# Row attentions: GpSimd writes VectorE's part of the masks, and the 16-bit mask has two buffers

## The chip, the cores and the metric

One core of a Trainium2 chip runs the whole kernel as one program. Its engines each follow a list of instructions of their own and meet at semaphores: TensorE (PE in the profile, with its weight loads as PEld), VectorE (DVE), ScalarE (ACT), GpSimd (POOL), and SyncE (SP), which here only starts transfers between the chip's memory and SBUF. The metric is the time of one execution on the device in microseconds (us); of several executions the median counts.

## The reference

The network has eight layers over a table x of 4096 rows with 128 columns: four graph layers, which use one matrix adj of 4096x4096, and four expert layers between them. Each layer adds its result to x. Two of the graph layers are attentions over the rows of adj, and only these two matter here:

```
def _L1_gnn_ref(x, adj, W, a):                      # second graph layer, "leaky"
    Wh = x @ W
    e_src, e_dst = Wh @ a[:d_out], Wh @ a[d_out:]
    e = leaky_relu(e_src[:, None] + e_dst[None, :], 0.2)
    mask = (adj > 0) | jnp.eye(N, dtype=bool)
    alpha = softmax(where(mask, e, NEG_INF), axis=1)
    return alpha @ Wh

def _L2_gnn_ref(inputs, adj, H_v):                  # third graph layer, "scaled"
    scores = squeeze(inputs @ H_v, -1)
    mask = adj != 0.0
    logits = where(mask, adj * scores[None, :], neg)
    m = max(logits, axis=1, keepdims=True)
    e = where(mask, exp(logits - m), 0.0)
    return (e / where(s > 0, s, 1.0)) @ inputs      # s: the row sums of e
```

## The kernel before

The layers run one after the other. The two attentions share one function, row_attention_stage, called with the kind "leaky" (names in the profile begin with l1a) and "scaled" (l2a). It goes through adj in 32 tiles of 128 rows and 4096 columns in fp32, 2 MB each. A holds four of them (AB = 4, l1a_tiles and l2a_tiles in the profile); L, of the same shape, holds two (LB = 2). SyncE has loaded the first four tiles by the start of the stage; the load of tile t+4 into the place of tile t is issued when a_used says that tile t is no longer read, and landed[q] says that it is there.

For a tile, the engines do this. The line numbers are those of the kernel before.

- **Scaled, VectorE, stage_a:** it writes mask, 0 or -1e30 in 16 bits, from the tile (line 1191), multiplies the tile in place by the row of scores (line 1193), and adds mask and takes the row maxima in one instruction (line 1195, named CUSTOM_DVE_ANT_0, with a short instruction that reads the maxima out). Line 1198 makes c1, the offset for the exponential, and counts up masked. Since line 1193 overwrites the tile, the mask must be made ahead of it.
- **Scaled, ScalarE:** the exponential from A to L in two halves (line 1264), each half after masked; then a_used is counted up.
- **Leaky:** the mask lies in A itself. ScalarE turns the right half of the tile into 1 where adj is absent (find_absent, line 1250), VectorE the left half (line 1173). VectorE then clears the diagonal block (line 1176), subtracts the scaled mask from the row of scores and takes the maxima (line 1178), and makes c1 and c2 with four instructions of one element per partition (lines 1181 to 1188), the last of which counts up masked. ScalarE writes the other branch of the leaky function to L (line 1258), and VectorE merges both in stage_c, in two halves (line 1206), into A.
- **Both, TensorE and ScalarE:** TensorE turns the tile in four steps of eight blocks of 128x128 (line 1327) into PSUM, ScalarE copies each step out to PT (line 1273, with the exponential in the leaky kind), and TensorE multiplies PT with the features R (line 1342), one step behind the turning. TensorE waits for l_ready, copied and out_read; ScalarE for masked and turned.
- **Both, VectorE, stage_o:** three tiles later it divides by the row sums and adds to x (lines 1213 to 1222).

VectorE's order is stage_a of the next tile, stage_c of this one (leaky), stage_o of an older one. ScalarE's order in the leaky kind is L of the next tile, find_absent of the one after, and the four copies of this one. These orders are written out by hand in the functions called tiles. GpSimd has no work in either attention.

Elsewhere GpSimd works: in the expert layers split_low (line 280) subtracts a 16-bit part from fp32 weights and inputs, while VectorE picks the two best experts (lines 247 to 258, in top2).

Of the kernel before, what the change touches and what calls it, by code (L numbers as in the profile page):

```python
# [6 lines left out]
BF16 = mybir.dt.bfloat16  # L7
ALU = mybir.AluOpType
# [4 lines left out]
P = 128  # L13
N = 4096
T = N // P
# [1107 lines left out]
def row_attention_stage(core, kind, stream, row, own, R, tag):  # L1123
# [5 lines left out]
    with ExitStack() as mine:  # L1129
# [6 lines left out]
        if leaky:  # L1136
            off = sb("off", [P, P])
        else:
            mask = mine.enter_context(nc.sbuf_tensor(tag + "_mask", [P, N], BF16))
        a_used = [core.sem(f"{tag}a_used{i}") for i in range(AB)]  # L1140
        absent = core.sem(tag + "absent")
        masked = core.sem(tag + "masked")
        b_done = core.sem(tag + "b_done")
        l_ready = core.sem(tag + "l_ready")
        l_free = core.sem(tag + "l_free")
# [5 lines left out]
        with nc.Block() as block:  # L1151
# [8 lines left out]
            def _(dve):  # L1160
# [6 lines left out]
                def stage_a(it, q):  # L1167
                    t, l = it * AB + q, q % LB
                    a = A[:, q, :]
                    dve.wait_ge(landed[q], it * 16 + 16)  # L1170
                    if leaky:
                        dve.wait_ge(absent, t + 1)
                        nc.vector.tensor_scalar(A[:, q, 0:HALF], A[:, q, 0:HALF], 0.0, None, ALU.is_le)
                        dve.drain()
                        diag = A[:, q:q + 1, ds(t * P, P)]
                        nc.vector.tensor_tensor(diag, diag, off[:, :].unsqueeze(1), ALU.mult)
                        dve.drain()
                        nc.vector.tensor_tensor_reduce(a, row[:, :], a, 1.0 / TINY, -3.0 * BIG, ALU.subtract, ALU.max,
                                                       top[:, q:q + 1])
                        dve.drain()  # L1180
                        nc.vector.tensor_tensor(top[:, q:q + 1], top[:, q:q + 1], own[:, ds(t, 1)], ALU.add)
                        dve.drain()
                        nc.vector.scalar_tensor_tensor(c1[:, q:q + 1], top[:, q:q + 1], 0.2, top[:, q:q + 1],
                                                       ALU.mult, ALU.max)
                        dve.drain()
                        nc.vector.scalar_tensor_tensor(c2[:, q:q + 1], own[:, ds(t, 1)], 0.2, c1[:, q:q + 1],
                                                       ALU.mult, ALU.subtract)
                        nc.vector.tensor_tensor(c1[:, q:q + 1], own[:, ds(t, 1)], c1[:, q:q + 1],
                                                ALU.subtract).then_inc(masked, 1)
                    else:  # L1190
                        nc.vector.tensor_scalar(mask[:, :], a, 0.0, -BIG, ALU.is_equal, ALU.mult)
                        dve.drain()
                        nc.vector.tensor_tensor(a, a, row[:, :], ALU.mult)
                        dve.drain()
                        nc.vector.tensor_tensor_reduce(a, a, mask[:, :], 1.0, -3.0 * BIG, ALU.add, ALU.max,
                                                       top[:, q:q + 1])
                        dve.drain()
                        nc.vector.tensor_scalar(c1[:, q:q + 1], top[:, q:q + 1], -0.1 * BIG, -1.0, ALU.max,
                                                ALU.mult).then_inc(masked, 1)

# [39 lines left out]
                tiles(T // AB - 1, False, True)  # L1240
                for t in range(T - OB + 1, T):
                    stage_o(t, t % OB)

            @block.scalar
            def _(act):
# [979 lines left out]
```

## Time and profile before

| what | us |
|---|---|
| median of 3 runs | 5324.31 (5321.32 to 5331.34) |
| the profiled execution | 5320.63 |
| its span, first to last instruction | 5318.9 |
| leaky attention (l1a) | about 684 to 1127 |
| scaled attention (l2a) | about 3976 to 4402 |

Over the span TensorE is busy for 85%, VectorE 64%, ScalarE 55% and GpSimd 22%. A busy share is a mean over stages with different limits, so a change inside one stage has to be read from that stage: from the order of time of one tile, and from what each engine waits for. In the rows below, a row of the order of time has the start in us from the span's beginning, the duration in us, the engine, the line, the operation, what it writes and reads, how many instructions are merged, and in brackets the idle time ahead of it with the work that ended it.

### The profile page before, as it was taken

To read this page: it belongs to the slowest core of one execution; us is meant where nothing else is said; L and a number is where in the kernel's file an instruction comes from. 1 tells how busy PE (TensorE), PEld (TensorE's weight loads), DVE (VectorE), ACT (ScalarE), POOL (GpSimd) and SP (SyncE) were. 2 spreads that over 40 slices of the span, in tenths; PEclk is the share of its full clock that TensorE was granted. 3 is DMA by queue.
4 is the path that set the end of the run, shared out by engine and by line. 5 is a ranking of instruction groups with operands and counts; after the bars stand their busy time and mean duration, and the time that the engine had idled before them with its cause. 6 is when DMAs were issued, how large, how long until landed. Compare 5 with 4: busy or idle time off the path is not lost. (4 is left out here: it accounts for less than half of the span.)

```text
span 5318.9 us, 81992 instructions
## 1 busy us (share of the span) xinstructions
PE 4528.3 (85%) x29008; PEld 2599.3 (49%) x29008; DVE 3393.2 (64%) x5356; ACT 2905.2 (55%) x4561; POOL 1149.5 (22%) x1980
## 2 busy tenths in 40 slices
PE   7778878858999989999999998888949886785998
PEld 3666668843333333333333333333318884574665
DVE  8875578846666366664566645555439995787554
ACT  6644467745556646655555554444536564464555
POOL 6100000013311232121422214432110000002555
PEclk9989989979999989999899988999969998897999
DMA  2750134400000000000000000000014430292000
GB/s 88 268 194 0 64 111 152 153 30 1 1 1 1 1 1 1 1 1 1 1 1 1 1 1 1 1 1 1 1 64 172 160 110 12 104 335 98 0 0 16
DMA packets 33686, 285.76 MB, mean 54 GB/s; under 512 B 5989, under 2 KB 14069, under 8 KB 16810
## 3 DMA queue, kind: packets, MB, share of 16 engines
q1 hardware_dynamic: 33450, 282.82, 14.5%
q8 instruction: 123, 2.02, 0.2%
q14 instruction: 113, 0.93, 0.1%
HBM read 280.71 MB, written 2.10 MB: 53 GB/s over the span
## 5 line engine op out<-in xcount | busy, mean ns | idle before, releaser
L2060 DVE TENSOR_REDUCE l1f_pm<-banks 128x1 f32<-128x512 f32 (+3 forms) x2304 | 1365.9, 641 | 760.7 <-PE banks L1727 483.6
L1869 ACT ACTIVATE l1f_PT<-banks 128x512 f32<-128x512 f32 (+3 forms) x2304 | 1135.1, 564 | 860.7 <-PE banks L1753 650.5
L1769 PE MATMUL banks<-l1f_PT,l1f_V 128*64 128x512 f32 (+3 forms) x4608 | 1059.1, 581 | 0.0
L1727 PE MATMUL banks<-l1f_kT,l1f_qT 96*128 96x512 f16 (+3 forms) x2304 | 813.7, 389 | 30.1 <-DVE l1f_pm L2060 27.4
L1753 PE MATMUL banks<-l1f_qT,l1f_kT 99*128 99x512 f16 (+3 forms) x2304 | 701.6, 371 | 22.3 <-ACT l1f_PT L1869 19.3
L1769 PEld LDWEIGHTS banks<-l1f_PT,l1f_V 128*64 128x64 f32 x4608 | 285.1, 138 | 503.3 <-issue 251.6
L1727 PEld LDWEIGHTS banks<-l1f_kT,l1f_qT 96*128 96x128 f16 x2304 | 229.3, 101 | 504.9 <-DVE l1f_pm L2060 290.7
L1753 PEld LDWEIGHTS banks<-l1f_qT,l1f_kT 99*128 99x128 f16 x2304 | 217.5, 99 | 312.2 <-ACT l1f_PT L1869 178.4
L1342 PE MATMUL banks<-l1g_R,l1a_PT 128*128 128x129 f32 x2048 | 260.7, 281 | 32.4 <-ACT l1a_PT L1273 22.9
L1342 PE MATMUL banks<-l2g_R,l2a_PT 128*128 128x129 f32 x2048 | 258.1, 279 | 30.9 <-ACT l2a_PT L1273 26.6
L1342 PEld LDWEIGHTS banks<-l1g_R,l1a_PT 128*128 128x128 f32 x2048 | 243.6, 195 | 47.0 <-ACT l1a_PT L1273 30.1
L1342 PEld LDWEIGHTS banks<-l2g_R,l2a_PT 128*128 128x128 f32 x2048 | 241.4, 193 | 44.1 <-ACT l2a_PT L1273 37.7
L607 POOL TENSOR_TENSOR l3e_halves<-l3e_hid,l3e_halves 128x512 f16<-128x512 f32 (+1 forms) x192 | 221.4, 1155 | 179.4 <-ACT l3e_halves L556 161.8
L1937 POOL TENSOR_TENSOR l1f_m<-l1f_nm,l1f_zero 128x4 f16<-128x4 f32 x128 | 27.4, 214 | 951.9 <-DVEq L2065 948.9
L620 DVE SCALAR_TENSOR_TENSOR l3e_hid<-banks,l3e_sil 128x512 f32<-128x512 f32 (+1 forms) x192 | 132.5, 690 | 124.1 <-ACT l3e_sil L595 124.1
L872 PE MATMUL banks<-l0a_Rs,l0a_high 128*128 128x258 f16 x1024 | 177.6, 275 | 38.8 <-DVE l0a_low L896 38.8
L872 PE MATMUL banks<-l3a_Rs,l3a_high 128*128 128x256 f16 x1024 | 175.6, 275 | 37.2 <-DVE l3a_low L896 37.2
L595 ACT ACTIVATE l3e_sil<-banks 128x512 f32<-128x512 f32 (+1 forms) x192 | 114.3, 595 | 169.4 <-PE banks L286 169.4
L1273 ACT ACTIVATE l1a_PT<-banks 128x1024 f32<-128x1024 f32 x128 | 127.6, 1020 | 132.6 <-PE banks L1327 132.6
L1931 POOL TENSOR_TENSOR l1f_qT<-l1f_rest,l1f_qT 32x512 f16<-32x512 f32 x128 | 147.0, 1149 | 219.0 <-ACT l1f_rest L1854 213.5
L224 PE MATMUL banks<-ident,x_normed 128*128 128x128 f32 x256 | 47.1, 370 | 167.6 <-DVE x_normed L193 167.6
L1273 ACT ACTIVATE l2a_PT<-banks 128x1024 f32<-128x1024 f32 x128 | 128.6, 1019 | 111.1 <-PE banks L1327 104.0
(423 smaller groups left out, 7973.7 us busy)
## 6 DMA issues: line engine op xcount, KB each, us to landing
l0a_tiles<-adjT_dram SPq DMA_DIRECT2D x32, 2048.0 KB, 8.3
l1a_tiles<-adj_dram SPq DMA_DIRECT2D x32, 2048.0 KB, 8.0
l2a_tiles<-adj_dram SPq DMA_DIRECT2D x32, 2048.0 KB, 8.0
l3a_tiles<-adjT_dram SPq DMA_DIRECT2D x32, 2048.0 KB, 8.2
l3f_w<-L_ffn_w_dram SPq DMA_DIRECT2D x2, 1364.0 KB
out_dram<-x_nat SPq DMA_DIRECT2D x1, 2048.0 KB, 8.8
l2f_w<-L_ffn_expert_w_dram SPq DMA_DIRECT2D x3, 384.0 KB, 5.0
l0f_w<-L_ffn_W_dram SPq DMA_DIRECT2D x1, 1024.0 KB, 5.4
```

Source lines behind the costliest of these rows:

```text
L595: nc.scalar.activation(sil[0:m, c, :], core.psum[c][0:m, :], ACT.Silu, scale=1.0 / WEIGHT_UNIT).then_inc(silued, 1)
L607: nc.gpsimd.tensor_tensor(halves[0:m, b, c, 1, :], hid[0:m, b, c, :], halves[0:m, b, c, 0, :], ALU.subtract).then_inc(split, 1)
L620: nc.vector.scalar_tensor_tensor(hid[0:m, s % 2, c, :], core.psum[C + c][0:m, :], 1.0 / WEIGHT_UNIT, sil[0:m, c, :], ALU.mult, ALU.mult).t ...
L872: last = nc.tensor.matmul(core.psum[q % 2][:, 0:2 * width], high[:, q % S, block_j], Rs[:, j, :, :].rearrange("p k w -> p (k w)"), start=( ...
L1273: nc.scalar.activation(PT[:, 2 * b:2 * b + 2, :], core.banks[:, 2 * (b % 2):2 * (b % 2) + 2, :], ACT.Exp if leaky else ACT.Copy).then_inc( ...
L1342: last = nc.tensor.matmul(core.psum[4 + q % OB][:, 0:D + 1], PT[:, j // GT, j % GT * P:(j % GT + 1) * P], R[:, j, :], start=(j == 0), stop ...
L1727: last = nc.tensor.matmul(bank[:, 0:width], h.qT[0:STACK, u // QS % QBUFS, e, r * P:(r + 1) * P], h.kT[0:STACK, n % 2, c * GW:c * GW + wid ...
L1753: last = nc.tensor.matmul(bank[:, lo:GW], h.kT[:, n % 2, j * P:(j + 1) * P], h.qT[:, w // 2 % QBUFS, e + ee, lo:GW], start=True, stop=not ...
L1769: last = nc.tensor.matmul(core.psum[OUT][ee * VW:(ee + 1) * VW, lo:GW], h.V[:, n % 2, j, :], h.PT[:, k % SLOTS, ee, lo:GW], start=(j == 0) ...
L1869: nc.scalar.activation(h.PT[:, k % SLOTS, ee, lo:GW], core.psum[b % SCORE_BANKS][:, lo:GW], ACT.Exp, scale=ROOT).then_inc(s["exped"], 1)
L1931: nc.gpsimd.tensor_tensor(dst, h.rest[lo:lo + HD, sch.rank[x] % 2, :], dst, ALU.subtract)
L2060: nc.vector.tensor_reduce(h.pm[:, r, c:c + 1], ring_bank(x)[:, 0:width], AX.X, ALU.max).then_inc(s["m_read"], 1)
```

## The change

GpSimd takes over the part of the masks that VectorE made. In the scaled kind it writes the whole 16-bit mask, which now has two buffers, one for even and one for odd tiles; a new semaphore mask_free says that VectorE's reduction has read a buffer, and starts at 2. In the leaky kind it overwrites the left half of the tile in A with 0 or 1. A new semaphore found says that the mask of a tile is made; VectorE waits for it at the head of stage_a. GpSimd waits for the tile's load, and in the scaled kind for mask_free. All else stays.

```diff
--- before.py
+++ after.py
@@ -1136,10 +1136,12 @@
         if leaky:
             off = sb("off", [P, P])
         else:
-            mask = mine.enter_context(nc.sbuf_tensor(tag + "_mask", [P, N], BF16))
+            mask = mine.enter_context(nc.sbuf_tensor(tag + "_mask", [P, LB, N], BF16))
         a_used = [core.sem(f"{tag}a_used{i}") for i in range(AB)]
         absent = core.sem(tag + "absent")
         masked = core.sem(tag + "masked")
+        found = core.sem(tag + "found")
+        mask_free = core.sem(tag + "mask_free")
         b_done = core.sem(tag + "b_done")
         l_ready = core.sem(tag + "l_ready")
         l_free = core.sem(tag + "l_free")
@@ -1168,10 +1170,9 @@
                     t, l = it * AB + q, q % LB
                     a = A[:, q, :]
                     dve.wait_ge(landed[q], it * 16 + 16)
+                    dve.wait_ge(found, t + 1)
                     if leaky:
                         dve.wait_ge(absent, t + 1)
-                        nc.vector.tensor_scalar(A[:, q, 0:HALF], A[:, q, 0:HALF], 0.0, None, ALU.is_le)
-                        dve.drain()
                         diag = A[:, q:q + 1, ds(t * P, P)]
                         nc.vector.tensor_tensor(diag, diag, off[:, :].unsqueeze(1), ALU.mult)
                         dve.drain()
@@ -1188,13 +1189,11 @@
                         nc.vector.tensor_tensor(c1[:, q:q + 1], own[:, ds(t, 1)], c1[:, q:q + 1],
                                                 ALU.subtract).then_inc(masked, 1)
                     else:
-                        nc.vector.tensor_scalar(mask[:, :], a, 0.0, -BIG, ALU.is_equal, ALU.mult)
-                        dve.drain()
                         nc.vector.tensor_tensor(a, a, row[:, :], ALU.mult)
                         dve.drain()
-                        nc.vector.tensor_tensor_reduce(a, a, mask[:, :], 1.0, -3.0 * BIG, ALU.add, ALU.max,
+                        nc.vector.tensor_tensor_reduce(a, a, mask[:, l, :], 1.0, -3.0 * BIG, ALU.add, ALU.max,
                                                        top[:, q:q + 1])
-                        dve.drain()
+                        dve.drain().then_inc(mask_free, 1)
                         nc.vector.tensor_scalar(c1[:, q:q + 1], top[:, q:q + 1], -0.1 * BIG, -1.0, ALU.max,
                                                 ALU.mult).then_inc(masked, 1)
 
@@ -1240,6 +1239,21 @@
                 tiles(T // AB - 1, False, True)
                 for t in range(T - OB + 1, T):
                     stage_o(t, t % OB)
+
+            @block.gpsimd
+            def _(pool):
+                if not leaky:
+                    pool.sem_inc(mask_free, LB)
+                for t in range(T):
+                    q = t % AB
+                    pool.wait_ge(landed[q], t // AB * 16 + 16)
+                    if leaky:
+                        nc.gpsimd.tensor_scalar(A[:, q, 0:HALF], A[:, q, 0:HALF], 0.0, None,
+                                                ALU.is_le).then_inc(found, 1)
+                    else:
+                        pool.wait_ge(mask_free, t + 1)
+                        nc.gpsimd.tensor_scalar(mask[:, q % LB, :], A[:, q, :], 0.0, -BIG, ALU.is_equal,
+                                                ALU.mult).then_inc(found, 1)
 
             @block.scalar
             def _(act):
```

VectorE's list for one tile of the scaled kind in the steady loop, where the output step follows the scale factor (l2a_tiles is A, l2a_c is c1, l2a_den the row sums; ISA with l2a_top is the reduction). Before:

```order
L1191 TENSOR_SCALAR l2a_mask<-l2a_tiles 128x4096
L1193 TENSOR_TENSOR l2a_tiles<-l2a_tiles,x_normedT 128x4096
L1195 ISA l2a_tiles,l2a_top<-l2a_tiles,l2a_mask 128x4096
L1195 ISA l2a_top 128x1
L1198 TENSOR_SCALAR l2a_c<-l2a_top 128x1
L1211 REGISTER_ALU
L1215 TENSOR_SCALAR l2a_den<-banks 128x1
L1217 TENSOR_TENSOR l2a_den<-l2a_den,banks 128x1
L1219 RECIPROCAL l2a_den<-l2a_den 128x1
L1222 ISA
L1222 SCALAR_TENSOR_TENSOR x_nat<-banks,l2a_den,x_nat 128x128
L1191 TENSOR_SCALAR l2a_mask<-l2a_tiles 128x4096
```

and now:

```order
L1192 TENSOR_TENSOR l2a_tiles<-l2a_tiles,x_normedT 128x4096
L1194 ISA l2a_tiles,l2a_top<-l2a_tiles,l2a_mask 128x4096
L1194 ISA l2a_top 128x1
L1197 TENSOR_SCALAR l2a_c<-l2a_top 128x1
L1210 REGISTER_ALU
L1214 TENSOR_SCALAR l2a_den<-banks 128x1
L1216 TENSOR_TENSOR l2a_den<-l2a_den,banks 128x1
L1218 RECIPROCAL l2a_den<-l2a_den 128x1
L1221 ISA
L1221 SCALAR_TENSOR_TENSOR x_nat<-banks,l2a_den,x_nat 128x128
L1173 REGISTER_ALU
L1192 TENSOR_TENSOR l2a_tiles<-l2a_tiles,x_normedT 128x4096
```

The mask is gone from the list, and the product follows the output step directly, behind the wait for found.

VectorE's list for one tile at the start of the leaky kind (l1a_off clears the diagonal, x_normedT holds the row of scores, l1a_c are c1 and c2). Before:

```order
L1173 TENSOR_SCALAR l1a_tiles<-l1a_tiles 128x2048
L1176 TENSOR_TENSOR l1a_tiles<-l1a_tiles,l1a_off 128x128
L1178 ISA l1a_tiles,l1a_top<-x_normedT,l1a_tiles 128x4096
L1178 ISA l1a_top 128x1
L1181 TENSOR_TENSOR l1a_top<-l1a_top,l1g_own 128x1
L1183 SCALAR_TENSOR_TENSOR l1a_c<-l1a_top 128x1
L1186 SCALAR_TENSOR_TENSOR l1a_c<-l1g_own,l1a_c 128x1
L1188 TENSOR_TENSOR l1a_c<-l1g_own,l1a_c 128x1
L1206 SCALAR_TENSOR_TENSOR l1a_tiles<-l1a_tiles,l1a_c,l1a_L 128x2048 x2
```

and now:

```order
L1177 TENSOR_TENSOR l1a_tiles<-l1a_tiles,l1a_off 128x128
L1179 ISA l1a_tiles,l1a_top<-x_normedT,l1a_tiles 128x4096
L1179 ISA l1a_top 128x1
L1182 TENSOR_TENSOR l1a_top<-l1a_top,l1g_own 128x1
L1184 SCALAR_TENSOR_TENSOR l1a_c<-l1a_top 128x1
L1187 SCALAR_TENSOR_TENSOR l1a_c<-l1g_own,l1a_c 128x1
L1189 TENSOR_TENSOR l1a_c<-l1g_own,l1a_c 128x1
L1205 SCALAR_TENSOR_TENSOR l1a_tiles<-l1a_tiles,l1a_c,l1a_L 128x2048 x2
```

The half mask has left the list, and the diagonal block is the first instruction of stage_a.

GpSimd's list around the leaky kind now (l1g_R is the ones column of the features, the branches are the borders of program parts):

```order
L1389 MEMSET l1g_R 128x32
L1386 UNCONDITIONAL_BRANCH
L1243 UNCONDITIONAL_BRANCH
L1251 TENSOR_SCALAR l1a_tiles<-l1a_tiles 128x2048 x32
L1153 UNCONDITIONAL_BRANCH
```

All 32 half masks stand one after the other with nothing between them; in the scaled kind 32 masks of 128x4096 stand in the same way. Before, GpSimd's list had no instruction there.

## Rows read from the trace of the kernel before

**Rows 1.** Busy us (instructions) by engine; TensorE clock; DMA share; GB/s: both stages.

```profile
684.00:1127.00 443.00, 376.76 (x3068) 353.04 (x3069) 360.26 (x378) 303.61 (x197) 0.00 (x0) 0.97 0.37 133
3976.00:4402.00 426.00, 367.97 (x3072) 348.77 (x3072) 386.19 (x288) 251.11 (x193) 0.00 (x0) 0.97 0.38 138
```

**Rows 2.** Order of time, scaled attention, VectorE, one tile.

```profile
4101.97 4.42 DVE L1193 TENSOR_TENSOR l2a_tiles<-l2a_tiles,x_normedT 128x4096 f32<-128x4096 f32 x1
...
4110.86 0.08 DVE L1195 DVE_READ_ACCUMULATOR2_ANT l2a_top<- 128x1 f32 x1
...
4112.37 2.29 DVE L1191 TENSOR_SCALAR l2a_mask<-l2a_tiles 128x4096 bf16<-128x4096 f32 x1
```

**Rows 3.** Order of time, scaled attention, VectorE: the first and the last mask.

```profile
3976.07 2.29 DVE L1191 TENSOR_SCALAR l2a_mask<-l2a_tiles 128x4096 bf16<-128x4096 f32 x1 [5.84 <-PEq L1434]
...
4370.48 2.29 DVE L1191 TENSOR_SCALAR l2a_mask<-l2a_tiles 128x4096 bf16<-128x4096 f32 x1
```

**Rows 4.** Order of time, leaky attention, one tile.

```profile
836.48 1.94 ACT L1273 ACTIVATE l1a_PT<-banks 128x1024 f32<-128x1024 f32 x2
836.61 1.23 DVE L1173 TENSOR_SCALAR l1a_tiles<-l1a_tiles 128x2048 f32<-128x2048 f32 x1 [0.76 <-ACT l1a_tiles L1250]
...
837.55 2.05 PE L1342 MATMUL banks<-l1g_R,l1a_PT 128*128 128x129 f32 x16 [0.19 <-ACT l1a_PT L1273]
...
838.41 4.42 DVE L1178 CUSTOM_DVE_ANT_0 l1a_tiles<-x_normedT,l1a_tiles 128x4096 f32<-128x4096 f32 x1
...
843.18 1.02 ACT L1273 ACTIVATE l1a_PT<-banks 128x1024 f32<-128x1024 f32 x1 [1.64 <-PE banks L1327]
...
843.57 0.15 DVE L1188 TENSOR_TENSOR l1a_c<-l1g_own,l1a_c 128x1 f32<-128x1 f32 x1
...
844.10 3.70 ACT L1258 ACTIVATE l1a_L<-l1a_tiles,l1a_c 128x4096 f32<-128x4096 f32 x1
...
847.70 1.90 ACT L1250 ACTIVATE l1a_tiles<-l1a_tiles 128x2048 f32<-128x2048 f32 x1
...
849.50 1.93 ACT L1273 ACTIVATE l1a_PT<-banks 128x1024 f32<-128x1024 f32 x2
```

**Rows 5.** GpSimd by line: shapes, count | busy us, mean ns | idle before it.

```profile
L280 POOL TENSOR_TENSOR l3f_xs<-x_normedT,l3f_xs 128x4096 f16<-128x4096 f32 x1 | 8.0, 7959 | 418.5 <-ACT l3f_xs L273 418.5
...
L1973 POOL TENSOR_SCALAR l1f_scale<-l1f_sums 128x4 f32<-128x4 f32 x32 | 6.3, 197 | 5.6 <-issue 5.6
...
L2001 POOL TENSOR_SCALAR l1f_yscale<-l1f_ysum 128x16 f32<-128x16 f32 x8 | 1.7, 211 | 1.3 <-issue 1.3
...
L99 POOL TENSOR_SCALAR_AFFINE_SELECT ident<-ident 128x128 f32<-128x128 f32 x1 | 0.3, 292 | 0.2 <-POOL ident L96 0.2
```

**Rows 6.** Order of time, the last expert layer's gates: VectorE beside GpSimd.

```profile
4877.47 0.43 DVE L251 TENSOR_TENSOR l3gate_cand<-l3gate_cand,l3gate_order 128x256 f32<-128x256 f32 x1
...
4878.24 7.96 POOL L280 TENSOR_TENSOR l3f_xs<-x_normedT,l3f_xs 128x4096 f16<-128x4096 f32 x1 [418.49 <-ACT l3f_xs L273]
4878.47 8.02 DVE L255 TENSOR_TENSOR l3gate_hot<-l3gate_cand,l3gate_pick 128x256 f32<-128x256 f32 x1
...
4891.66 5.53 POOL L280 TENSOR_TENSOR l3f_w3s<-l3f_w,l3f_w3s 128x2728 f16<-128x2728 f32 x1
...
4892.06 0.42 DVE L247 TENSOR_REDUCE l3gate_second<-l3gate_rest 128x32 f32<-128x256 f32 x1
```

**Rows 7.** Order of time, SyncE's queue; the page's transfers (KB each, us to landing).

```profile
843.42 0.33 SPq L130 DMA_DIRECT2D l1a_tiles<-adj_dram  x1
...
l1a_tiles<-adj_dram SPq DMA_DIRECT2D x32, 2048.0 KB, 8.0
```

**Rows 8.** Order of time, start of the leaky attention.

```profile
675.62 3.71 ACT L1250 ACTIVATE l1a_tiles<-l1a_tiles 128x2048 f32<-128x2048 f32 x2 [0.35 <-PEq L1372]
...
691.62 0.15 DVE L1188 TENSOR_TENSOR l1a_c<-l1g_own,l1a_c 128x1 f32<-128x1 f32 x1
```

## The prediction

> **What bounds the kernel now.** The change touches two stages only, the row attentions, so the first view is the table of busy time in the two stretches in which they run [rows 1]: 443 us for the leaky one (l1a), 426 us for the scaled one (l2a), 32 tiles of 128 rows each. GpSimd (POOL) does nothing in either. VectorE (DVE) is busy for 386.19 of 426 us in l2a, the most of any engine there; in l1a TensorE leads with 376.76 of 443 us, and VectorE has 360.26. A share of busy time doesn't say who is waited for, so I then followed one tile of each stage in the order of time.
>
> In l2a [rows 2] VectorE runs its whole list without a gap: the product from 4101.97, the reduction, which ends at 4110.86 + 0.08 = 4110.94, a few short instructions, and the next tile's mask (2.29 us) at 4112.37. So 8.97 us pass from the product's start to the reduction's end, and 10.40 us to the next mask. The mask and the drain behind it make it a tile of about 12.8 us. From the first mask at 3976.07 to the last at 4370.48 there are 31 intervals and 394.4 us [rows 3], 12.72 us each. VectorE sets the pace in l2a.
>
> In l1a [rows 4] it doesn't, though it looks nearly as busy. ScalarE's order for a tile is: two copies out of PSUM (836.48), a third and a fourth as TensorE delivers them (the fourth at 843.18, after 1.64 us of waiting for TensorE), then the activation that writes L (844.10, 3.70 us), then its own half of the next mask (847.70, 1.90 us), and the next tile's copies at 849.50. From 836.48 to 849.50 are 13.02 us, and every step in them waits for ScalarE or TensorE. In between, TensorE's product at 837.55 waits for the first copy, so the loop runs through both. VectorE has waited 0.76 us for ScalarE when it starts its half of the mask at 836.61, and it hands over its result at 843.57 + 0.15 = 843.72, 0.38 us before ScalarE gets to it at 844.10. **The mask on VectorE is on the path that sets the end in l2a, and not in l1a.**
>
> **What is removed.** In l2a 32 masks of 2.29 us with their drains; the product can start 2.37 us earlier in each tile (12.77 to 10.40 us). In l1a 32 half masks of 1.23 us with drain and pause; from 836.61 to the reduction at 838.41 are 1.80 us, of which the next step, the diagonal block, keeps about 0.40, so 1.40 us go. In l1a they only lengthen the lead of VectorE over ScalarE, from 0.38 to 1.78 us. The gain there is zero: ScalarE's and TensorE's loop of 13.02 us is late next, as it was before.
>
> **What is added: how long is one mask on GpSimd?** No row shows it, so I bound it. The same operation stands in the trace with tiny tiles: 197 ns for 4 elements and 211 ns for 16 [rows 5], which is 14/12 = 1.17 ns per further element. The nearest larger one-input instruction is the affine select of 128 elements, 292 ns; from 211 at 16 that is 81/112 = 0.72 ns per element. The far end is the two-input subtraction of 128x4096, 7.96 us, 1.94 ns per element. With a fixed 0.2 us a mask of 4096 elements then takes 3.15 us at the lowest, 4.98 us by the operation's own slope, 7.96 us at the most. I take the middle of the two one-input slopes, 0.95 ns: **P = 4.1 us** for l2a and, with 2048 elements, **H = 2.15 us** for l1a.
>
> **What the mask collides with.** This is the main point, and the trace shows it in another layer [rows 6]. A VectorE product of 256 elements with two operands in SBUF takes 0.43 us at 4877.47. The like one at 4878.47, issued 0.23 us after GpSimd began its 7.96 us subtraction, takes 8.02 us: it finishes 0.29 us after GpSimd does. A reduction with one operand, at 4892.06, takes 0.42 us in the midst of GpSimd's next instruction. So a VectorE instruction with two SBUF operands doesn't run beside a GpSimd instruction that reads SBUF; it stands until that one is done. In both attentions VectorE's long instructions are of this kind (the product with row and the reduction with mask in l2a; the reduction with row and the merge with L in l1a). The mask isn't hidden: it is put in series again, at GpSimd's speed.
>
> **l2a, summed.** mask has two buffers, so GpSimd's mask of tile t+2 is released by the end of the reduction of tile t, always at the same place. Queued behind it on VectorE are the one-element scale factor and the output step, 1.43 us in all (10.40 - 8.97), which have at most one SBUF operand and run beside it; then comes the product of t+1, which stands until the mask is done. GpSimd's start comes about 0.1 us after the release, and the product held in [rows 6] ended as if begun 0.13 us before GpSimd's end (4878.47 + 8.02 - 0.42 against 4886.20); I let these cancel. A tile is then 8.97 + P, as long as this is over 10.40: 13.07 us. Thirty intervals are like this; the last has no mask left ahead of it. 30 x 13.07 + 10.40 = 402.5 against 394.4, so +8.1 us. At the start two masks are released at once and both run ahead of the first product: 2 x 4.1 = 8.2 where 2.37 stood, +5.8 us. Together **+13.9 us**. The pace breaks even near P = 3.8.
>
> **l1a, summed.** Here GpSimd waits for the tile's load alone. The load of four tiles ahead is issued at 843.42 and lands some 8.0 us later [rows 7], at about 851.4. In the changed kernel VectorE's reduction then runs (it starts some 1.4 us earlier than now, at about 850.1 in that tile, and takes 4.42 us [rows 4]), so GpSimd waits for its end and goes in ahead of the four tiny instructions behind it, the first of which adds two SBUF operands. What ScalarE waits for comes H later, with 1.78 us of lead to pay it from: 2.15 - 1.78 = 0.37 us a tile, 30 times, +11 us. At the start all four tiles have been loaded, and the four half masks alternate with the first tile's instructions: 675.62 + 4 x 2.15, and some 5.4 us of own work for each of the first two tiles, put the second hand-over at 695.0, against 691.62 + 0.15 = 691.8 now [rows 8]: +3 us. Together **+14 us**.
>
> SBUF takes the second buffer, no DMA is moved, and SP's queue waits for ScalarE and TensorE as before.
>
> The sum is +28 us on the profiled execution's own 5320.63 us: **5349 us**. The median of the runs, 5324.31, is 3.7 us above that execution, and I leave this difference in the range.
>
> **Rivals.** *GpSimd is as slow with one operand as with two*, P = 7.96, H = 4.1: l2a 30 x 16.93 + 10.40 - 394.4 = +124, and +13.5 at the start; l1a 30 x 2.32 = +70, and +11. That gives 5539 us. For it speaks that it is the only long row of GpSimd's arithmetic; against it that an instruction with one operand reads half as much. *GpSimd runs at the pace of the affine select*, P = 3.15, H = 1.67: l2a -20.4 and +3.9, l1a 0 and +1, so 5305 us; any P from 3.3 to 3.7 ends within 10 us of now. For it speaks that the affine select also compares, and reads and writes as much per element. The Trainium skill's "GPSIMD Engine Reference", in its section on engine selection, says that GpSimd does one-input work at roughly one element a cycle, which with its 1.2 GHz would make P 3.4 us, an estimate, and the time about 5317 us. No row here shows that pace for this operation; the 1.17 ns slope is against it, the 0.72 ns slope for it. *The port isn't held*: the block in [rows 6] is between two instructions with two operands each, and a GpSimd instruction with one operand might let VectorE through. Then VectorE's tile in l2a falls to 10.40, and TensorE's 367.97/32 = 11.5 us [rows 1] becomes the pace: 31 x 11.5 = 356.5 against 394.4, -38 us, 5283 us. It would decide from the point where VectorE's product keeps its 4.42 us while a mask runs. Nothing in the trace speaks for it but that the pair isn't shown.
>
> **How the numbers follow.** A measurement of this kernel can't tell a change below about 0.2%, 10.6 us. The forecast, P from 3.75 to 5.5 (5331 to about 5420 us), has 0.34; the fast GpSimd, P below 3.75, has 0.33, of which 0.10 ends below 5310; the slow GpSimd has 0.26; the free port 0.07. So faster 0.17, same 0.23, slower 0.60. Beyond P = 4 each further microsecond of P costs some 49 us (32 in l2a, 15 and 2 in l1a). The range of 5300 to 5500 reaches up to P = 7.2; it leaves out the free port and the upper part of the slow case, about 0.19.
>
> **What would show it.** Right: in l2a the product's row takes P + some 3 us where it took 4.42, the reduction stays at 4.42, and tiles follow each other at 8.97 + P; in l1a the reduction stays at 4.42 and the tiny instruction after it takes about H; ScalarE begins to wait for VectorE before its write of L, by H - 1.78. Wrong, if the product keeps 4.42 us beside a mask; if in l1a the half mask falls into another place, such as the merge with L, where nobody waits for it; or if P lies outside 3.15 to 7.96 us.

## The result, and the profile after

The changed kernel takes 5635.55 us (5634.04 to 5638.22), against 5323.06 us (5321.32 to 5331.34) for the kernel before beside it: 1.0585 times as long, 95% interval 1.0572 to 1.0598. The profiled execution's span is 5634.8 us, 315.9 more than the 5318.9 of before. The forecast of 5349 us had the direction, but not the size, and the range ended at 5500.

The loss by stage, between instructions that both programs have: up to the leaky attention +0.6 us, the leaky attention **+57.7**, the expert layer behind it, which nobody touched, **+7.2**, the scaled attention **+253.5**, all behind that -3.1. The +7.2 are no clear effect of the change: in the nine traces that have the leaky attention of before, that expert layer takes between 2834.1 and 2847.4 us, and here it takes 2844.8. The stretches of the two attentions, in the columns of [rows 1]:

```profile
676.00:1192.00 516.00, 395.92 (x3072) 374.73 (x3072) 424.20 (x353) 310.42 (x199) 231.77 (x43) 0.90 0.31 114
4041.00:4719.00 678.00, 421.96 (x3064) 406.76 (x3065) 622.43 (x252) 252.56 (x193) 447.32 (x32) 0.81 0.24 87
```

VectorE looks busier in the scaled stage, 622 us where [rows 1] has 386, although its masks are gone. Most of this is standing, that is an instruction which has been issued but gets no further; the profile counts it as busy. The stage waits for VectorE: ScalarE spends 280.1 us waiting for c1. TensorE's granted clock is lower too, 0.81 of full speed in this stage and 0.90 in the leaky one, where [rows 1] has 0.97 in both. In the leaky stage, where TensorE is part of the loop, it is busy for 396 us in place of 377 with about as many matmuls; what that adds to the loss there wasn't separated. The page's groups of GpSimd's masks and VectorE's product:

```profile
L1255 POOL TENSOR_SCALAR l2a_mask<-l2a_tiles 128x4096 bf16<-128x4096 f32 x32 | 447.3, 13979 | 201.5 <-DVEq L1196 192.6
...
L1192 DVE TENSOR_TENSOR l2a_tiles<-l2a_tiles,x_normedT 128x4096 f32<-128x4096 f32 x32 | 451.9, 14122 | 27.7 <-POOL l2a_mask L1255 20.0
...
L1251 POOL TENSOR_SCALAR l1a_tiles<-l1a_tiles 128x2048 f32<-128x2048 f32 x32 | 227.6, 7114 | 276.6 <-DMA l1a_tiles<-adj_dram 239.2
```

**One mask of 4096 elements is 13.98 us on GpSimd.** The product, 4.42 us in [rows 2], now has a mean of 14.12. One tile in the order of time:

```profile
4300.10 13.98 POOL L1255 TENSOR_SCALAR l2a_mask<-l2a_tiles 128x4096 bf16<-128x4096 f32 x1 [6.42 <-DVEq L1196]
...
4301.53 14.24 DVE L1192 TENSOR_TENSOR l2a_tiles<-l2a_tiles,x_normedT 128x4096 f32<-128x4096 f32 x1 [0.29 <-issue]
...
4315.88 4.42 DVE L1194 CUSTOM_DVE_ANT_0 l2a_tiles<-l2a_tiles,l2a_mask 128x4096 f32<-128x4096 f32 x1
...
4320.50 13.98 POOL L1255 TENSOR_SCALAR l2a_mask<-l2a_tiles 128x4096 bf16<-128x4096 f32 x1 [6.42 <-DVEq L1196]
```

The mask starts when the reduction has freed its buffer, the product right behind it stands, and the reduction keeps 4.42 us. From mask to mask are 20.40 us, where [rows 3] gives 12.72. The product ends at 4315.77, so that with its own 4.42 us it ran as if begun at 4311.35, while GpSimd's row runs to 4314.08: it was let in **2.73 us before GpSimd's end**. The mask holds it for 11.25 us, not for 13.98. Why it is let in early isn't shown.

A leaky tile:

```profile
816.14 4.43 DVE L1179 CUSTOM_DVE_ANT_0 l1a_tiles<-x_normedT,l1a_tiles 128x4096 f32<-128x4096 f32 x1
816.39 9.40 POOL L1251 TENSOR_SCALAR l1a_tiles<-l1a_tiles 128x2048 f32<-128x2048 f32 x1 [10.51 <-DMA l1a_tiles<-adj_dram]
...
820.74 3.33 DVE L1182 TENSOR_TENSOR l1a_top<-l1a_top,l1g_own 128x1 f32<-128x1 f32 x1 [0.16 <-issue]
...
824.73 1.28 ACT L1272 ACT_TABLE_LOAD   x1 [1.77 <-DVE l1a_c L1189]
```

GpSimd, released by its load, stands until the reduction is over (9.40 us, where the half mask alone is 5.36), then goes in ahead of the addition of one element per partition, which takes 3.33 us; ScalarE now waits 1.77 us for what hangs on it. In other tiles the load lands elsewhere and the diagonal block is what stands:

```profile
829.97 5.36 POOL L1251 TENSOR_SCALAR l1a_tiles<-l1a_tiles 128x2048 f32<-128x2048 f32 x1 [4.18 <-DMA l1a_tiles<-adj_dram]
831.76 1.99 DVE L1177 TENSOR_TENSOR l1a_tiles<-l1a_tiles,l1a_off 128x128 f32 x1 [2.01 <-ACT l1a_tiles L1264]
```

The diagonal block ends at 833.75, 1.58 us before GpSimd does. A half mask holds VectorE for about 3.5 us of its 5.36. Of the 32 tiles, the addition stands in 16 (3.3 to 3.4 us), the diagonal block in 13 (2.0 to 3.7 us) and the reduction in two (7.65 and 7.77 us). The mean leaky tile is 15.06 us (from the first to the last reduction, 685.5 to 1152.4, 31 intervals), against 13.39 before.

Of the +57.7 us some 10.8 have arisen by the second tile's hand-over to ScalarE, and some 48 in the tiles behind it. In these ScalarE waits 25.8 us for c1 and c2, where before it waited for them in none. But TensorE, too, waits longer for the tile that VectorE merges; after and before (us in total, times, the longest, which is the stage's first):

```profile
PE banks L1341 <- DVE l1a_tiles L1205: 65.7, 23, 30.3
...
PE banks L1327 <- DVE l1a_tiles L1206: 30.8, 19, 19.5
```

Without the longest that is 35.4 us in place of 11.3. How the two waits share the loss isn't shown.

### The profile page after: what moved, and what is told of

Read it like the earlier page. It is cut to its first block and busy times, and to the rows that moved or that the text cites. A ratio compares the mean times of both kernels' runs of the same rounds, so it can differ in the third digit from the quotient of the medians.

```text
span 5634.8 us, 82017 instructions
## 1 busy us (share of the span) xinstructions
PE 4610.6 (82%) x29008; PEld 2684.2 (48%) x29008; DVE 3686.0 (65%) x5292; ACT 2911.1 (52%) x4561; POOL 1826.4 (32%) x2044
## 5 line engine op out<-in xcount | busy, mean ns | idle before, releaser
L1255 POOL TENSOR_SCALAR l2a_mask<-l2a_tiles 128x4096 bf16<-128x4096 f32 x32 | 447.3, 13979 | 201.5 <-DVEq L1196 192.6
L1356 PE MATMUL banks<-l2g_R,l2a_PT 128*128 128x129 f32 x2048 | 307.8, 314 | 206.8 <-ACT l2a_PT L1287 206.3
L1192 DVE TENSOR_TENSOR l2a_tiles<-l2a_tiles,x_normedT 128x4096 f32<-128x4096 f32 x32 | 451.9, 14122 | 27.7 <-POOL l2a_mask L1255 20.0
L1356 PEld LDWEIGHTS banks<-l2g_R,l2a_PT 128*128 128x128 f32 x2048 | 292.5, 227 | 216.2 <-ACT l2a_PT L1287 215.1
L1251 POOL TENSOR_SCALAR l1a_tiles<-l1a_tiles 128x2048 f32<-128x2048 f32 x32 | 227.6, 7114 | 276.6 <-DMA l1a_tiles<-adj_dram 239.2
L1356 PE MATMUL banks<-l1g_R,l1a_PT 128*128 128x129 f32 x2048 | 272.6, 289 | 42.2 <-ACT l1a_PT L1287 32.8
L1356 PEld LDWEIGHTS banks<-l1g_R,l1a_PT 128*128 128x128 f32 x2048 | 257.1, 204 | 54.6 <-ACT l1a_PT L1287 37.6
L1278 ACT ACTIVATE l2a_L<-l2a_tiles,l2a_c 128x2048 f32<-128x2048 f32 x64 | 127.6, 1996 | 280.1 <-DVE l2a_c L1197 280.1
```

Source lines behind the costliest of these rows:

```text
L1251: nc.gpsimd.tensor_scalar(A[:, q, 0:HALF], A[:, q, 0:HALF], 0.0, None, ALU.is_le).then_inc(found, 1)
L1255: nc.gpsimd.tensor_scalar(mask[:, q % LB, :], A[:, q, :], 0.0, -BIG, ALU.is_equal, ALU.mult).then_inc(found, 1)
L1356: last = nc.tensor.matmul(core.psum[4 + q % OB][:, 0:D + 1], PT[:, j // GT, j % GT * P:(j % GT + 1) * P], R[:, j, :], start=(j == 0), stop ...
```

## The experiments

**The theory:** GpSimd's compare is far slower than any row of before showed, and VectorE's two-operand instructions stand behind it; nothing else costs much. **Rivals:** a wait in series by the semaphores, too few buffers, or mere waiting for a late mask without any block. An experiment's time without an interval is that of a single execution.

**Each half of the change alone.** In the first run the new GpSimd list is made with `range(T if leaky else 0)` and the scaled stage keeps VectorE's mask, in the second `range(0 if leaky else T)` and the leaky stage keeps VectorE's half.

> Only the leaky attention has GpSimd's masks; the scaled one is as before. Both theories: the leaky attention keeps what the changed kernel shows, 57.7 us more than before (1187.5 - 1129.2 - 0.6 us, by GpSimd's fills that stand before and behind it). If the 7.2 us that the untouched head layer behind it gained come with it, 5388 us, otherwise 5381 us. If the two attentions disturb each other, it lies outside 5375 to 5395 us.

> Only the scaled attention has GpSimd's masks; the leaky one is as before. It keeps the 253 us that this stage gained in the changed kernel: 5576 us (5570 to 5585). One tile 20.3 us, the product 14.2 us, the reduction 4.42 us, GpSimd's mask 13.98 us.

Leaky alone 5382.54 us, 1.0119 of before (1.0102 to 1.0135), or +64; scaled alone 5567.53 us, 1.0469 (1.0452 to 1.0487), or +249. Together +313, which is the whole loss: the two parts add and don't visibly disturb each other. Scaled alone ends 2.5 us below the expected range.

**A mask that nobody waits for.** VectorE keeps its own masks; GpSimd compares a row of scores into a spare buffer.

```diff
+                for t in range(0 if leaky else T - 2):
+                    pool.wait_ge(masked, t + 1)
+                    nc.gpsimd.tensor_scalar(spare[:, :], row[:, :], 0.0, -BIG, ALU.is_equal, ALU.mult)
+                    pool.drain()
```

> The kernel before, and in the scaled attention GpSimd writes beside it a spare mask, from the row of scores into a buffer that nobody reads; it starts when the maxima of a tile are known, as in the changed kernel, and nobody waits for it. Theory of the port: VectorE's instructions with two SBUF operands stand until GpSimd has done reading, some 11.2 us a tile. If VectorE's own mask, with one operand, runs in the meantime, a tile takes 8.97 + 11.2 = 20.2 us and the kernel about 5550 us; if it stands too, 22.6 us a tile and about 5620 us. Rival, that the time went into waiting for a slow mask: nobody waits here, a tile stays at 12.8 us and the kernel at 5323 us.

5695.52 us, more than the change itself. The order of time shows which instruction stands:

```profile
4208.45 13.98 POOL L1249 TENSOR_SCALAR l2a_spare<-x_normedT 128x4096 bf16<-128x4096 f32 x1 [11.51 <-DVE l2a_c L1199]
4209.60 14.97 DVE L1192 TENSOR_SCALAR l2a_mask<-l2a_tiles 128x4096 bf16<-128x4096 f32 x1
...
4224.65 4.42 DVE L1194 TENSOR_TENSOR l2a_tiles<-l2a_tiles,x_normedT 128x4096 f32<-128x4096 f32 x1
```

No semaphore leads from GpSimd to VectorE here, so waiting for a late mask is refuted: it is the block. I had expected too little, since the instruction that stands is now VectorE's own mask, with one operand in SBUF. It ends at 4224.57, 2.14 us after GpSimd's 4222.43, and is 2.29 us long by itself: it was held for all but 0.15 us of the 13.98, not for 11.25, and a tile takes 25.48 us.

**Writing without reading.** Four fills per tile in place of the spare mask, some 14 us of GpSimd.

```diff
-                    nc.gpsimd.tensor_scalar(spare[:, :], row[:, :], 0.0, -BIG, ALU.is_equal, ALU.mult)
+                    for k in range(4):
+                        nc.gpsimd.memset(spare[:, :], 0.0)
+                        pool.drain()
```

> As the run with the spare mask, but GpSimd fills the spare buffer with zeros four times (some 3.6 us each, 14.4 us a tile) and reads nothing. Theory of the port, by reading: the product and the reduction keep 4.42 us, and the kernel stays at 5323 us, or, if VectorE's own mask stands behind a fill, at up to 5323 + 30 x 3.6 = 5430 us. Rival, that any work of GpSimd stops VectorE's two-operand instructions: 14 us a tile more, above 5600 us.

5396.53 us. VectorE's instructions by line (shortest, median, longest in ns):

```profile
L1192 DVE TENSOR_SCALAR l2a_mask<-l2a_tiles x32: 2282/2358/5430, 3970.1 to 4385.5; 128x4096 bf16<-128x4096 f32 x32
L1194 DVE TENSOR_TENSOR l2a_tiles<-l2a_tiles,x_normedT x32: 4424/4425/4426, 3972.4 to 4388.1; 128x4096 f32<-128x4096 f32 x32
```

The product never stands behind a fill; the one-operand mask does at times. VectorE's 31 intervals grow by 21 us (415.4 against 394.4). The rest is the stage's end: VectorE's list for it is over at 4417.40, the last fill at 4478.78, and only then does VectorE go on, after 62.38 us of idling.

**Fills in the mask's place.** The scaled half of the change with its semaphores and buffers, but four zero fills instead of the compare; the mask's values are left out.

> The scaled attention of the change with all its semaphores, but in place of the mask GpSimd fills the mask buffer with zeros four times, some 14.4 us a tile: the mask's values are left out, the waits and GpSimd's time are kept, and GpSimd reads nothing. The leaky attention is as before. Theory of the port: VectorE's product and reduction keep 4.42 us, GpSimd's own pace of 14.4 to 15 us a tile is what is left, and the kernel takes about 5323 + 31 x 1.9 = 5380 us (up to 5410). Rival, that the semaphores put GpSimd's time in series with VectorE's: 8.97 + 14.4 = 23.4 us a tile and above 5640 us.

5382.14 us.

```profile
4201.72 4.43 DVE L1194 TENSOR_TENSOR l2a_tiles<-l2a_tiles,x_normedT 128x4096 f32<-128x4096 f32 x1 [3.99 <-POOL l2a_mask L1254]
```

VectorE waits some 4 us per tile for found, and its product and reduction keep 4.42 us; the tile, 14.34 us, is GpSimd's pace. The same semaphores with a pass as long as the compare that doesn't hold VectorE save 185 of the 249 us. Handing over isn't the price.

**Four buffers in place of two.**

```diff
-            mask = mine.enter_context(nc.sbuf_tensor(tag + "_mask", [P, LB, N], BF16))
+            mask = mine.enter_context(nc.sbuf_tensor(tag + "_mask", [P, 3, N], BF16))
+            masks = [mask[:, i, :] for i in range(3)] + [core.xn[:, :, :].rearrange("p t d -> p (t d)")]
...
```

> The scaled attention of the change with four mask buffers in place of two (the fourth in fp32, in a table that is free at that time), so that GpSimd may run ahead as far as the tiles are loaded; the leaky attention is as before. Theory of the port: GpSimd and VectorE still take turns, a tile stays at 20 to 21 us, and the kernel at 5560 to 5590 us; only the place where GpSimd gets in may move. Rival, that two buffers release the mask too late: a tile falls to GpSimd's 14 us and the kernel to about 5365 us.

5603.63 us, where two buffers gave 5567.53; some 10 us of the difference lie ahead of the stage, in the expert layer (2847.4 against 2837.5 us), and the time is 14 us above the expected range.

```profile
4203.36 15.41 DVE L1197 CUSTOM_DVE_ANT_0 l2a_tiles<-l2a_tiles,l2a_mask 128x4096 f32<-128x4096 f32 x1
```

Now the reduction stands in 20 of the 32 tiles and the product in 11: the block moves to another instruction, and the mask itself mostly takes 15.4 us or more, as it starts while an instruction of VectorE runs. The mean tile is 21.0 us, as expected. Two buffers weren't what made the tile long.

**What GpSimd's forms cost by themselves,** on 128x4096 fp32 at a place where no other engine works, each twice:

```diff
+                        nc.gpsimd.tensor_scalar(spare[:, :], xT, 0.0, -BIG, ALU.is_equal, ALU.mult)
...
+                        nc.gpsimd.tensor_scalar(xn, xT, 2.0, None, ALU.mult)
...
+                        nc.gpsimd.tensor_scalar(xn, xT, 2.0, 1.0, ALU.mult, ALU.add)
```

> The kernel before, with a block of GpSimd instructions behind the scaled attention in which no other engine works, each twice on 128x4096 from the row of scores: the mask of the change (compare and multiply, 16-bit output); the same with fp32 output; the comparison alone; the comparison of 2048; a multiplication alone; multiply and add; a copy; a subtraction of two operands; a fill. If GpSimd's price is set by the port that it reads through, all with one operand take about half of the subtraction's 8 us. If it is set by the number of arithmetic steps, the two-step forms take 13 to 14 us, the one-step forms about 10.5 us (twice the 5.36 us that 2048 elements took), the copy and the fill much less. If comparing is the dear step, the multiplications are cheaper than the comparisons of the same number of steps.

The groups by line; the mean in ns of one stands behind the comma:

```profile
L1469 POOL TENSOR_SCALAR trial_spare<-x_normedT 128x4096 bf16<-128x4096 f32 x2 | 28.0, 13991 | 435.7 <-DVEq L1465 435.5 <-issue 0.2
...
L1481 POOL TENSOR_SCALAR x_normed<-x_normedT 128x4096 f32<-128x4096 f32 x2 | 21.1, 10540 | 0.3 <-issue 0.3
...
L1475 POOL TENSOR_SCALAR x_normed<-x_normedT 128x4096 f32<-128x4096 f32 x2 | 21.1, 10534 | 0.3 <-issue 0.3
...
L1490 POOL TENSOR_TENSOR x_normed<-x_normedT 128x4096 f32<-128x4096 f32 x2 | 14.0, 7012 | 0.3
...
L1478 POOL TENSOR_SCALAR x_normed<-x_normedT 128x2048 f32<-128x2048 f32 x2 | 10.7, 5356 | 0.3 <-issue 0.3
...
L1484 POOL TENSOR_SCALAR x_normed<-x_normedT 128x4096 f32<-128x4096 f32 x2 | 7.2, 3604 | 0.3 <-issue 0.3
L1487 POOL COPY x_normed<-x_normedT 128x4096 f32<-128x4096 f32 x2 | 7.2, 3598 | 0.3
```

Compare and multiply is 13.99 us (L1469; 13.98 with an fp32 result, so the 16-bit output isn't it). A compare alone (L1475) and a multiply alone (L1481) are both 10.5 us, so comparing isn't it either. Multiply **and add** in one instruction (L1484) is 3.60 us, as long as a copy (L1487). A subtraction of two operands (L1490) is 7.01. So neither the operand count nor the number of arithmetic steps orders the prices: with the same operand a two-step form runs at 0.88 ns per element, a one-step form at 2.57 and another two-step form at 3.41. And the mask's 13.98 us in the changed kernel are its own length, not a wait for VectorE. The Trainium skill's "GPSIMD Engine Reference", section 4.1 on engine selection, puts one-input work at roughly line rate, by its 1.2 GHz an estimate of 3.4 us. Copy and multiply-add agree (3.60 us); a compare alone, a multiply alone and the two in one don't, and there the measurement decides. Why the forms differ stays open.

**A quick pass in the mask's place.** The scaled half again, with the 3.60 us form; the mask's values are left out.

```diff
-                        nc.gpsimd.tensor_scalar(mask[:, q % LB, :], A[:, q, :], 0.0, -BIG, ALU.is_equal,
-                                                ALU.mult).then_inc(found, 1)
+                    nc.gpsimd.tensor_scalar(mask[:, q % LB, :], A[:, q, :], 0.0, 0.0, ALU.mult,
+                                            ALU.add).then_inc(found, 1)
```

> The scaled block of the changed kernel alone, with its waits and its two buffers, but GpSimd's pass over the tile is multiply and add by zero (the form that took 3.60 us for 4096 elements alone) in place of compare and multiply (13.98 us); the leaky blocks are as before. Left out: the mask's values, so that zeros are added to the scores. Theory (only the duration of this GpSimd form was wrong in the prediction): the same structure at about 3.6 us loses nothing. If GpSimd holds the product to its own end, the tile is 8.97 + 3.6 = 12.57 us and the time 5318.6 + 30 x 12.57 + 10.4 - 394.4 + about 5 for the start = about 5317; if the last 2 us or more of the pass hold nothing, VectorE falls under what ScalarE and TensorE need (11.83 us a tile when ScalarE made half of the mask) and the time goes to 5293 at the least. So 5293 to 5318, with products of 5 to 8 us. Rival (a pass of GpSimd that VectorE waits for costs more than VectorE's own mask whatever its length, by handing over and taking turns): a tile over 12.9 us, 5325 or more.

5320.92 us against 5325.15 beside it: ratio 0.9994 (0.9984 to 1.0003), no difference. It is 2.9 us above the expected range, which had started from 5318.6 us for the kernel before.

```profile
4197.67 3.61 POOL L1253 TENSOR_SCALAR l2a_mask<-l2a_tiles 128x4096 bf16<-128x4096 f32 x1 [9.00 <-DVEq L1198]
4199.42 6.13 DVE L1194 TENSOR_TENSOR l2a_tiles<-l2a_tiles,x_normedT 128x4096 f32<-128x4096 f32 x1 [0.56 <-issue]
```

The product still stands, and ends at 4205.55: 4.42 us of work from 4201.13, 0.15 us before GpSimd's end at 4201.28. The tile is 12.65 us (first product 3983.4, last 4375.4, 31 intervals); 8.97 + 3.6 gives 12.57. So with the right P the prediction's sum for this stage holds, and even the fastest arithmetic form that GpSimd showed would only have broken even.

**No left half mask at all in the leaky stage.** Lines 1173 and 1174 are taken out of the kernel before; that half of the mask is left out.

> The kernel before, without VectorE's left half of the mask in the leaky blocks (1.4 us a tile). Left out: that half of the mask, so that raw values stand in it. This is the most that moving it off VectorE could ever bring, at no price on GpSimd. Theory (in the leaky blocks ScalarE and TensorE set the 13.02 us a tile and VectorE has 1.8 us to spare): no gain, 5312 to 5320, and the tile stays at 13.0 to 13.4 us. Rival (VectorE is the bound there, and the change failed in the leaky block only by GpSimd's price): 31 x 1.4 = 43 us less, about 5276.

5323.56 us, ratio 0.9998 (0.9989 to 1.0008); 3.6 us above the expected range, but no different from the 5325.15 beside it. In its trace the leaky stage takes 487.9 us in place of 491.2, so that the 1.4 us a tile were worth some 3 us there and not 43: VectorE is hardly ever late in the leaky stage, and no engine could have earned more by relieving it.

**A version that is faster.** In the scaled stage ScalarE has room: 251 of 426 us busy [rows 1]. It makes the left half of the mask as 1 or 0, between its copies, and VectorE the right half; the reduction subtracts the mask with a large factor in place of adding -1e30, and the row of scores is scaled to match.

```diff
-                        nc.vector.tensor_scalar(mask[:, :], a, 0.0, -BIG, ALU.is_equal, ALU.mult)
+                        nc.vector.tensor_scalar(mask[:, l, HALF:N], A[:, q, HALF:N], 0.0, None, ALU.is_le)
...
+                    nc.scalar.activation(mask[:, q % LB, 0:HALF], A[:, q, 0:HALF], ACT.Relu, scale=-HUGE,
+                                         bias=1.0).then_inc(found, 1)
...
```

> The kernel before, but in the scaled attention ScalarE makes the left half of the mask (1 where adj is 0), between its first and second copy, where it waits 2.1 us for TensorE, and VectorE the right half; both say 1 or 0, and the reduction subtracts and scales by 2 to the 64th, by which the row of scores was divided. GpSimd stays idle there. If the loss came from whose port the mask reads through and not from moving it as such: VectorE's tile falls from 12.8 to about 11.7 us, TensorE's 11.5 us come next, and the kernel takes 5323 - 31 x 1.0 = about 5292 us (5283 to 5305). If ScalarE's extra 1.9 us delay the copies that TensorE waits for, no gain or a loss: 5323 us or above.

**5292.79 us, 0.9952 of before (0.9935 to 0.9968)**, half a per cent less and the best kernel of this study.

```profile
4098.46 1.23 DVE L1192 TENSOR_SCALAR l2a_mask<-l2a_tiles 128x2048 bf16<-128x2048 f32 x1
4099.83 4.43 DVE L1195 TENSOR_TENSOR l2a_tiles<-l2a_tiles,x_normedT 128x4096 f32<-128x4096 f32 x1
...
4104.37 4.42 DVE L1197 CUSTOM_DVE_ANT_0 l2a_tiles<-l2a_tiles,l2a_mask 128x4096 f32<-128x4096 f32 x1
...
4107.74 1.90 ACT L1257 ACTIVATE l2a_mask<-l2a_tiles 128x2048 bf16<-128x2048 f32 x1
...
4111.66 4.42 DVE L1195 TENSOR_TENSOR l2a_tiles<-l2a_tiles,x_normedT 128x4096 f32<-128x4096 f32 x1 [0.16 <-issue]
```

From product to product are 11.83 us. VectorE's instructions keep their lengths beside ScalarE's half mask (the reduction at 4104.37 takes 4.42 us), and 0.9 of the 12.72 us a tile are gone.

**And the leaky split moved.** On top of that, VectorE makes 3072 columns of the leaky mask and ScalarE 1024, where each made 2048 (`EDGE = 3 * N // 4` in place of HALF in the two lines).

> The scaled block with its mask shared by ScalarE and VectorE (5292.79 us), and in the leaky blocks the split of the mask moved: VectorE makes 3072 columns of it and ScalarE 1024, where they made 2048 each. Theory (VectorE has 1.8 us to spare in a leaky tile, ScalarE none): VectorE's share grows by about 0.7 us, ScalarE's falls by about 0.8, and the tile goes from 13.0 toward 12.5 to 12.8 us: 7 to 15 us less, 5278 to 5286. Rival (TensorE alone, or VectorE by then, sets the tile): no gain or a loss, 5290 to 5305.

5299.14 us against 5325.15 beside it, 0.9951 (0.9934 to 0.9967), above the expected 5286 us: no gain over the version without the second part that these intervals would show, each of them some 9 us wide to either side. Yet in the trace that part worked where it was made. Between the same two instructions of GpSimd the leaky stage takes 479.4 us (638.49 to 1117.91), against 491.2 in the quick-pass run beside it (638.00 to 1129.25). But the expert layer behind it takes 2853.1 us instead of 2841.2, as much longer as the leaky stage is shorter. That is one execution of each; by itself this layer varies from 2834.1 to 2847.4 us. The granted clock differs at its start, in stretches that begin 70 us behind that second instruction; of the quick-pass run:

```profile
1199.00:1299.00 100.00, 84.59 (x458) 38.66 (x458) 64.78 (x141) 53.03 (x105) 37.57 (x89) 0.86 0.00 1
1299.00:1399.00 100.00, 91.09 (x477) 37.01 (x476) 70.02 (x137) 55.41 (x111) 37.69 (x85) 0.98 0.00 1
```

and of this one:

```profile
1188.00:1288.00 100.00, 85.33 (x416) 39.58 (x417) 59.45 (x131) 48.00 (x96) 32.95 (x77) 0.77 0.00 1
1288.00:1388.00 100.00, 91.43 (x447) 37.64 (x447) 67.01 (x131) 54.41 (x106) 34.10 (x75) 0.91 0.00 1
```

TensorE is granted 0.77 and 0.91 of full speed instead of 0.86 and 0.98 and finishes 42 and 30 matmuls fewer in the same 100 us. In the other traces these two stretches are granted 0.86 to 0.88 and 0.93 to 1.00. The records hold two levels, 0.5 (1.2 GHz) and 1.0 (2.4 GHz), so TensorE spends more of that time at the lower one here. That the shorter leaky stage sets this off is not shown, nor that it costs all of the 11.9 us.

## Why the prediction missed

- **What bounds the kernel: right.** The scaled stage gained with ScalarE's half mask (11.83 us a tile), and the leaky one gained some 3 us, nothing that the median shows, without the left half mask.
- **How long one mask is on GpSimd: wrong, and this is the step that failed.** "What is added: how long is one mask on GpSimd?" bounded P by 3.15 and 7.96 us and took 4.1 for P, 2.15 for H. Measured are **13.98 and 5.36 us**. P lies outside the bounds, one of the prediction's own signs of being wrong. Both ends came from rows that don't carry so far: the slope from 4 to 16 elements (1.17 ns) and the affine select (0.72 ns) aren't the pace of a long instruction, and the two-operand subtraction isn't an upper bound for one operand, as the forms show. The prediction called one operand the lighter load ("reads half as much"): a copy and multiply-add bear that out (3.60 us against the subtraction's 7.01), compare and multiply (13.98) doesn't.
- **That the mask puts VectorE in series: right.** In the scaled stage the product stands in 31 of 32 tiles and the reduction in none, and the hand-over of a mask by itself costs little (the fills, the quick pass).
- **For how long it stands: wrong for this form.** "It stands until that one is done" held for the subtraction of [rows 6] and holds for the quick pass, but the two-step compare lets a two-operand instruction in 2.7 us before its end and the half mask some 1.9 us. The two errors pull against each other. With P = 13.98 and H = 5.36 held to the end, the prediction's own sums give 30 x 22.95 + 10.40 - 394.4 = +304.5 and +25.6 at the start in the scaled stage, and 30 x (5.36 - 1.78) = +107 and some +16 at the start in the leaky one, some +453 in all, far more than the measured +316. With the measured hold of 11.25 and 3.5 us they give 30 x 20.22 + 10.40 - 394.4 = +222.6 and +22.9, against +253.5 measured, and in the leaky stage 30 x 1.72 = +52 behind the start, against some 48.
- **The leaky stage: the mechanism was right for half of the tiles.** In the 14 tiles behind the start where the tiny addition stands, ScalarE waits 1.4 to 1.8 us ahead of L, which fits a hold of 3.5 us less the 1.78 of lead, and makes some 23 of the 48 us. In the others the diagonal block or the reduction stands, which the prediction didn't name as places, and TensorE's longer waits for the merge have no term in its sum. That the mean, +1.67 a tile, comes so near to 1.72 is therefore luck in good part. The start was put at +3 us; it cost 10.8.
- **No term, and none shown to be needed:** the +7.2 us in the expert layer behind the leaky stage lie within what that layer varies by.
- **The rivals.** The slow GpSimd (5539 us) was the nearest, and too mild. The fast one and the free port are refuted, the latter by the 14 us product. For P = 3.4 us the prediction's own sum comes to about 5315 us (30 x 12.37 + 10.40 - 394.4 = -12.9, +4.4 at the start and some +2.4 in the leaky stage), not to the 5317 that it states.

## What to carry to other kernels

An operation moved to another engine has a price only when a row shows it there, in that form and at that length; without one, the range must reach beyond the nearest rows, and one small kernel that runs the forms by themselves settles it. Before moving elementwise work to GpSimd, list what VectorE runs meanwhile: here each product with two SBUF operands that met a GpSimd pass over SBUF stood for most of that pass (11.25 of 13.98 us, 3.46 of 3.61), so the work wasn't hidden, only put in series at a slower pace. Look first for an engine that has room in that stage and beside which the late one's instructions keep their lengths; here it was ScalarE, for half of the work.

## What was unexpected of the hardware

- GpSimd's price depends on the fused form: multiply-add 3.60 us for 128x4096, a lone multiply 10.54, compare and multiply 13.98.
- The Trainium skill's "SBUF — State Buffer", in its section on the two separate sides, says that the port pair that VectorE and GpSimd share is held for the whole instruction. Of the instructions here, the product behind the quick pass and the one-operand mask behind the compare agree (let in 0.15 us before GpSimd's end); the product behind the slow compare doesn't, being let in 2.73 us ahead of it.
- VectorE's one-operand mask in 16 bits stands behind GpSimd too, even behind fills that only write (up to 5.43 us instead of 2.29), while the product with two operands doesn't stand behind a fill.
- With 11.8 us saved in one stage, the next one was 11.9 us longer in the same execution, at a granted clock of 0.77 and 0.91 in two of its first stretches instead of 0.86 and 0.98. That one caused the other is not shown.
